# Attention sums stored by head without a transpose, denominators inverted through DRAM, and their product taken per block on GpSimd

## What was changed

In attention the transposes, the reciprocals of the turned bank and the products leave the turn. VectorE's copy of the bank goes to DRAM as it is (128 partitions of 512 numbers for one head: dimension by query). The four rows of denominators are loaded back as 128 partitions of 16, inverted by one small reciprocal two turns later, and stored to `rden_dram`. In the blocks, the load reads the sums by dimension, so that they arrive as `aT` wants them, and reads each row of reciprocals spread over its head's 16 dimensions; GpSimd multiplies the two in two halves, and the T1 transposes and their two copies on ScalarE are gone. The load of a block now waits for the block before to be through W_o. The first block's W_o stands at steps 10 and 11 of the last head (T1 and W_o stood at steps 7 to 10), and its statistics each one step later; the filling of `xs_dram` with zeros moves from the start of the last head to turns 4 and 8. The reciprocals of the last two heads are taken within the first block's work.

```diff
+            def store_sums(m):
+                wait(sp, "o_sb", m + 1)
+                sp.dma_start(sums_dram[m], O_sb[:, m % 2]).then_inc(s_["o_out"], 16)
+
+            def load_denominators(m):
+                wait(sp, "o_out", 16 * (m + 1))
+                if m >= 2:
+                    wait(sp, "rd_sb", m - 1)
+                for c in range(QC):
+                    src = sums_dram[m, STRIP * c + HD:STRIP * c + HD + 1, :].rearrange("o (p f) -> (o p) f", f=S // P)
+                    sp.dma_start(den[c * STRIP:(c + 1) * STRIP, m % 2], src).then_inc(s_["den_in"], 16)
+
+            def store_reciprocals(m):
+                wait(sp, "rd_sb", m + 1)
+                sp.dma_start(rden_dram[m].rearrange("(p f) -> p f", p=P), rden[:, m % 2]).then_inc(s_["rd_out"], 16)
...
-                    if par == 0 and not first:
-                        store_att(it - 1)
+                    if n in (4, 8):
+                        first_block["fill"](sp, n // 4 - 1)
...
+                    if n >= 2:
+                        store_reciprocals(n - 2)
+                    if n >= 1:
+                        store_sums(n - 1)
+                        load_denominators(n - 1)
...
-                nc.vector.tensor_copy(O_sb, ps[:, ACC + par]).then_inc(s_["o_sb"], 1)
-
-            def normalise(m, par):
-                wait(dve, "oT_ps", m + 1)
-                oT = ps[:, ACC + par].rearrange("p (j c d) -> p j c d", j=CT, c=QC)
-                nc.vector.reciprocal(rden, oT[:, :, :, HD]).then_inc(s_["rden_sb"], 1)
...
-                nc.vector.tensor_tensor(dst, oT[:, :, :, 0:HD], rden.unsqueeze(3).to_broadcast([P, CT, QC, HD]),
-                                        ALU.mult).then_inc(s_["att_sb"], 1)
+                if m >= 2:
+                    wait(dve, "o_out", 16 * (m - 1))
+                nc.vector.tensor_copy(O_sb[:, par], ps[:, ACC + par]).then_inc(s_["o_sb"], 1)
+
+            def invert(m):
+                wait(dve, "den_in", 16 * QC * (m + 1))
+                if m >= 2:
+                    wait(dve, "rd_out", 16 * (m - 1))
+                nc.vector.reciprocal(rden[:, m % 2], den[:, m % 2]).then_inc(s_["rd_sb"], 1)
...
-                        if s == 5 and not (first and par == 0):
-                            normalise(n - 1, 1 - par)
+                        if s == 0 and n >= 2:
+                            invert(n - 2)
...
-                        if s == 4 and not (first and par == 0):
-                            transposes(n - 1, 1 - par)
...
-                            if s == 7:
-                                wait(pe, "att_sb", n)
+                            if s == 10:
+                                wait(pe, "o_sb", n)
                                 first_block["constants"](pe)
-                            if 7 <= s < 11:
-                                first_block["router"](pe, 0, first_block["T1"] + s - 7)
+                            if 10 <= s < 12:
+                                first_block["router"](pe, 0, first_block["Y"] + s - 10)
...
+    def load_sums(sp, m):
+        need(sp, r_ps, turn[(m - 1, Y + 1)] + 1 if m else 0)
+        if m == 4:
+            sp.wait_ge(*after["scaled"])
+        b, c = divmod(m, QC)
+        for k in range(KD):
+            heads = slice(b * H + k * (H // KD), b * H + (k + 1) * (H // KD))
+            sp.dma_start(aT[:, k], sums_dram[heads, STRIP * c:STRIP * c + HD, :]).then_inc(a_in, 16)
+            src = rden_dram[heads, c * CH:(c + 1) * CH].unsqueeze(1).to_broadcast([H // KD, HD, CH])
+            sp.dma_start(scale_in[:, k], src).then_inc(a_in, 16)
+
+    def scale(pool, r):
+        pool.wait_ge(a_in, 64 * (r + 1))
+        for k in range(KD):
+            i_ = nc.gpsimd.tensor_tensor(aT[:, k], aT[:, k], scale_in[:, k], ALU.mult)
+        i_.then_inc(at_sb, 1)
...
-        if use == Y:
+        if use == Y and by_rows:
+            pe.wait_ge(at_sb, r + 1)
+        elif use == Y:
             copied(pe, r, T1 + 1)
...
             for what, n, *at in ORDER:
-                if what == "S1":
+                if what == "T1" and by_rows:
+                    scale(pool, n)
+                elif what == "S1":
                     first_factors(pool, n)
```

More of the change, by code:

```diff
@@ L78, in emit @@
         attn_dram = dram("attn_dram", [T, D])
+        sums_dram = dram("sums_dram", [B * H, P, CH])
+        rden_dram = dram("rden_dram", [B * H, S])
         halves_dram = nc.dram_tensor("halves_dram", [4, B * H, HD, 2, S], F32, kind="Internal").ap()
@@ L87, in emit @@
         late_keys = prologue(**common)
-        layer(**common, attend=attention, late_keys=late_keys)
+        layer(**common, attend=attention, by_rows=True, late_keys=late_keys, sums_dram=sums_dram, rden_dram=rden_dram)
         flags = small[:, FLAGS:FLAGS + B * H // 2 + 1].bitcast(I32)
@@ L97, in emit @@
             prologue_shifted(**common)
-            layer(**common, attend=attention_shifted)
+            layer(**common, attend=attention_shifted, by_rows=False, sums_dram=None, rden_dram=None)
 def carve(t, at, *shape):
@@ L450, in prologue, with attention @@
     return late_keys
-def attention(nc, sem, ident, xT, V_all, decay, small, w_qk, w_unit, K_st, Q_st, work, ps, attn_dram, halves_dram, first_block, late_keys, **_):
+def attention(nc, sem, ident, xT, V_all, decay, small, w_qk, w_unit, K_st, Q_st, work, ps, halves_dram, first_block, late_keys, sums_dram, rden_dram, **_):
     probs = carve(work, 0, 3, S)
     Vg = carve(work, 10240, 2, KT, STRIP)
-    O_sb = carve(work, 11264, CH)
-    att = carve(work, 11776, KT, 2 * HD)
+    O_sb = carve(work, 11264, 2, CH)
     split = carve(work, 12288, 2, CH)
@@ L461, in attention @@
     wide = wide_mask(small)
-    rden = carve(small, 256, CT, QC)
+    den = carve(small, 256, 2, S // P)
+    rden = carve(small, 288, 2, S // P)
     bound = carve(small, 928, 2)
@@ L469, in attention @@
     ACC = 6
-    names = ("vg w proj_ps proj_free prep_link prep_sb sc_ps masked exp_done pv_done o_sb oT_ps rden_sb att_sb far_read far_sq far_sb").split()
+    names = ("vg w proj_ps proj_free prep_link prep_sb sc_ps masked exp_done pv_done o_sb rd_sb far_read far_sq far_sb").split()
     s_ = {n: sem("a_" + n) for n in names}
-    s_.update(att_out=sem("a_att_out"), stk0=sem("a_stk0"), stk1=sem("a_stk1"), out0=sem("a_out0"), out1=sem("a_out1"))
+    s_.update(o_out=sem("a_o_out"), den_in=sem("a_den_in"), rd_out=sem("a_rd_out"), stk0=sem("a_stk0"), stk1=sem("a_stk1"), out0=sem("a_out0"), out1=sem("a_out1"))
     bd_all, bd_link, flag = sem("a_bd_all"), sem("a_bd_link"), sem("a_flag")
@@ L565, in pair @@
                         load_halves(sp, K_st, Q_st, halves_dram, n + 1, 1 - par, s_[f"stk{1 - par}"])
-                    if par == 0 and not first:
-                        store_att(it - 1)
+                    if n in (4, 8):
+                        first_block["fill"](sp, n // 4 - 1)
                     if end:
-                        wait(sp, "att_out", 16 * H // 2)
+                        wait(sp, "o_out", 16 * H)
+                        wait(sp, "rd_out", 16 * H)
                         wait(sp, "w", NPAIR - PPU)
@@ L573, in pair @@
                         first_block["sync"](sp)
+                    if n >= 2:
[3 more added lines that the diff above has]
+                        load_denominators(n - 1)
+                    if end:
                         wait(sp, "sc_ps", n * NHALF)
@@ L583, in _ @@
             first_block["weights"](sp, 1)
-            store_att(NPAIR - 1)
+            store_sums(B * H - 1)
         @block.gpsimd
@@ L588, in _ @@
             first_block["gpsimd_start"](pool)
-            prime(pool, "vg", "w", "att_out", "stk0", "stk1", "out0", "out1", "far_sq", "far_sb")
+            prime(pool, "vg", "w", "o_out", "den_in", "rd_out", "stk0", "stk1", "out0", "out1", "far_sq", "far_sb")
             def values(m, par):
@@ L627, in pair @@
                         nc.gpsimd.partition_all_reduce(bound_all, bound, P, bass.bass_isa.ReduceOp.max).then_inc(bd_all, 1)
+                        first_block["scale"](pool, 0)
                         first_block["first_factors"](pool, 0)
@@ L634, in _ @@
             first_block["vector_start"](dve)
-            prime(dve, *"proj_free prep_link prep_sb masked o_sb rden_sb att_sb far_read".split())
+            prime(dve, *"proj_free prep_link prep_sb masked o_sb rd_sb far_read".split())
             def mask(turn, n, s, kt):
@@ L710, in pair @@
                                 set_flag()
+                            if s == 12:
                                 first_block["constants"](dve)
-                            if s == 11:
                                 first_block["first_statistics"](dve, 0)
-                            if s == 12:
+                            if s == 13:
                                 first_block["first_norm"](dve, 0)
-                            if s == 13:
+                            if s == 14:
```

(88 more changed lines are left out.)

## The program it belongs to

```python
# x: (2, 2048, 256), 16 heads of 16 dimensions, 16 routed experts of width 64, top 2, 2 shared experts of width 128
h = layernorm(x)
q, k, v = h @ W_q, h @ W_k, h @ W_v
latent = (k + v) @ W_down_kv
k_rec, v_rec = heads(latent @ W_up_k), heads(latent @ W_up_v)
scores = heads(q) @ k_rec.T / sqrt(256) * exp(-0.01 * |t - t'|)
out = softmax(scores) @ v_rec            # per head: 2048 x 16
x = x + layernorm(merge(out) @ W_o)
f = layernorm(x)
x = x + layernorm(shared_experts(f) + top2_routed_experts(f))
```

## The kernel as it stood

| | |
|---|---|
| time, median of 3 runs | 1386.06 us (1385.41 to 1390.76) |
| the profiled execution's own time | 1379.74 us |
| its span in the trace | 1378.0 us |
| TensorE busy (matmul) | 1261.4 us, 92% |
| ScalarE busy | 1051.9 us, 76% |
| VectorE busy | 727.7 us, 53% |
| GpSimd busy | 635.4 us, 46% |
| DMA | 211.89 MB, mean 154 GB/s |

### One profiled run, no edit

The page is one execution under the profiler, slowest core; times in us unless marked ns, Lnnn a source line. Parts: engine busy times, 40 slices in busy tenths (PEclk is TensorE's granted clock), DMA queues, the critical chain, the costliest instruction groups (busy, mean ns, idle before and its releaser), DMA issues. The chain is left out here.

```text
span 1378.0 us, 23838 instructions
## 1 busy us (share of the span) xinstructions
PE 1261.4 (92%) x8112; PEld 516.9 (38%) x8113; DVE 727.7 (53%) x1948; ACT 1051.9 (76%) x1419; POOL 635.4 (46%) x745
## 2 busy tenths in 40 slices
PE   7999999999999999999999999999978868789871
PEld 5722232322332222232322222232345546657540
DVE  5644545455454554545455444444235576676664
ACT  4579898898989989898898999999944434534532
POOL 3535454444544445454444555454104544324574
PEclk9999999999999999999999999999989988899996
DMA  7966676556766556676556764576942235558842
GB/s 210 307 163 155 161 151 161 119 136 159 156 161 128 153 131 157 162 150 160 122 133 160 157 127 100 120 145 131 256 100 99 85 112 168 165 176 244 254 124 92
DMA packets 141006, 211.89 MB, mean 154 GB/s; under 512 B 56848, under 2 KB 102544, under 8 KB 132624
## 3 DMA queue, kind: packets, MB, share of 16 engines
q1 hardware_dynamic: 133456, 192.27, 56.4%
q0 software_dynamic: 6144, 16.79, 3.8%
q10 hardware_dynamic: 1280, 1.25, 0.3%
HBM read 147.32 MB, written 67.11 MB: 156 GB/s over the span
## 5 line engine op out<-in xcount | busy, mean ns | idle before, releaser
L843 ACT ACTIVATE work<-ps 128x1024 f32<-128x1024 f32 (+1 forms) x1024 | 858.1, 932 | 80.8 <-DVE ps L641 37.3
L766 PE MATMUL ps<-work 128*32 128x512 f32 x4096 | 547.5, 607 | 1.1
L607 POOL TENSOR_TENSOR work<-work 128x512 f32<-128x512 f32 x248 | 258.3, 1042 | 380.1 <-DVE work L649 378.5
L754 PE MATMUL ps<-Q_st,K_st 64*128 64x512 f32 x2048 | 385.8, 451 | 10.0 <-POOLq L597 4.7
L754 PEld LDWEIGHTS ps<-Q_st,K_st 64*128 64x128 f32 x2048 | 166.0, 184 | 428.3 <-ACT work L843 373.0
L641 DVE TENSOR_TENSOR ps<-ps,small 128x256 f32<-128x256 f32 (+1 forms) x512 | 184.5, 360 | 252.7 <-PE ps L754 252.5
L649 DVE TENSOR_SCALAR work<-ps 128x512 f32<-128x512 f32 x248 | 171.1, 690 | 227.8 <-PE ps L754 227.8
L609 POOL TENSOR_SCALAR work<-work 128x512 f32<-128x512 f32 x248 | 163.8, 660 | 21.7
L766 PEld LDWEIGHTS ps<-work 128*32 128x32 f32 x4096 | 81.8, 108 | 172.9 <-issue 161.2
L2203 POOL DMA_INDIRECT xs_dram<-part,decay x64 | 67.0, 1046 | 58.6 <-DMA xs_dram<-part,decay 27.2
L2221 POOL DMA_INDIRECT xT<-y_dram,decay x64 | 65.8, 1028 | 58.7 <-DMA xT<-y_dram,decay 30.6
(11 more groups left out here) (187 smaller groups left out, 1128.3 us busy)
## 6 DMA issues: line engine op xcount, KB each, us to landing
K_st<-halves_dram SPq DMA_DIRECT2D x248, 256.0 KB, 6.0
Q_st<-halves_dram SPq DMA_DIRECT2D x248, 128.0 KB, 6.3
halves_dram<-work SPq DMA_DIRECT2D x56, 512.0 KB, 3.9
work<-xs_dram SPq DMA_DIRECT2D x96, 128.0 KB
y_dram<-work SPq DMA_DIRECT2D x48, 256.0 KB
work<-in_L_attn_x SPq DMA_DIRECT2D x16, 512.0 KB, 4.2
halves_dram<-K_st SPq DMA_DIRECT2D x8, 512.0 KB, 4.4
attn_dram<-work SPq DMA_DIRECT2D x16, 256.0 KB, 7.1
```

The source lines that it names most:

```text
L607: nc.gpsimd.tensor_tensor(p, p, p, ALU.mult).then_inc(s_["far_sq"], 1)
L754: m = nc.tensor.matmul(ps[:, half_of(turn, s, k) + c % 2], K_st[tile, par, a, kt * P:(kt + 1) * P], Q_st[tile, par, a, half * CH:(half + 1 ...
L766: m = nc.tensor.matmul(ps[STRIP * c:STRIP * (c + 1), ACC + par], Vg[:, par, kt], probs[:, probs_of(turn, s), chunk(c)], start=s == 0, stop ...
L843: nc.scalar.activation(probs[:, probs_of(turn, s), chunks[0] * CH:(chunks[-1] + 1) * CH], src, ACT.Exp, scale=SCALE).then_inc(s_["exp_done ...
```

## Forecast, written ahead of the run

The prediction took ScalarE's exponentials to bound attention. Its terms, 14.6 + 3 + 2 + 3 - 3.5 - 1 = 18 us saved, gave 1368 us, 8 times in 10 between 1357 and 1381.

## Timing with the edit

Run time went up by 1.2%.

| | before | after |
|---|---|---|
| time, median | 1385.74 us (four runs) | 1404.18 us (1399.45 to 1405.38, four runs) |
| ratio | | 1.0121, 95% interval 1.0091 to 1.0152 |
| the profiled execution's own time | 1379.74 us | 1399.45 us |
| span in the trace | 1378.0 us | 1394.1 us |

The change made the kernel slower by 1.2%, 17 us by the ratio and 18 us by the medians. Each trace is one execution: that of the kernel before took 1379.74 us, about 6 us less than its median, and that of the changed kernel 1399.45 us, about 5 us less than its median, so differences of a few us between two traces show little.

The account below looks back on a forecast made before the run.

Parts of the forecast that it names:

- Attention: In attention: transposes leave every turn, so ScalarE's gap behind them closes, 31 turns x 0.47 = 14.6 us gained.
- The hand-over to block 1: Between attention and W_o of block 1: the T1 transposes and copies in front of it go, 3 us saved.
- The product on GpSimd: In seven blocks: two products of about 1.04 us ahead of the scatters, 0.5 us a block, 3.5 us lost.
- The blocks' gain: In the other six blocks: copies costing 1.1 us leave ScalarE, perhaps half on the chain, 3 us saved.
- The other side: Late loads and GpSimd's queued products delay seven blocks by 3 us each, attention gives 5 us: 1402 us; slower 0.06.

## Review

### Why the prediction was wrong

The prediction was 1368 us, with faster at 0.86; the kernel took 1404.18 us against 1385.74 us before (ratio 1.0121).

**Main cause.** W_o of a block had to wait for an instruction that stands in GpSimd's in-order list behind scatters of an earlier block, and those wait for that block's routing (the choice of experts, which gives the row numbers). Before, TensorE had no tie to that list at this point. A clear of one column (0.11 us) at that place in the kernel before, with W_o waiting for it, cost 1.43% (1.09 to 1.76), about 20 us, by itself; the changed kernel with the product moved ahead of those scatters took 0.9909 of the time before (0.9873 to 0.9945) where the change took 1.0121.

**Attention: right.** The prediction counted 31 gaps of 0.47 us, 14.6 us, from the transposes in each head, and 1 us more for the last head and its end. In the trace after, ScalarE runs 261 exponentials in 218.53 us without a gap, and the logits of block 0 start 17.2 us earlier (1000.39 us, 1017.59 before). The store, the four small loads and the second reciprocal cost nothing that can be seen there.

**The hand-over to block 1: right.** Counted: 3 us from the transposes and copies in front of its W_o. W_o of block 1 started at 1005.29 us after, 1025.00 before: 19.7 us earlier, 2.5 more than the logits of block 0.

**The product on GpSimd: the step that failed.** It was counted as two pieces of 1.04 us ahead of the scatters, 0.5 us for each of seven blocks, 3.5 us: the prediction priced what the product would hold up behind it, and not what stood in front of it. In blocks 2 to 7 the product started within 0.03 us of the end of a scatter in front of it, and W_o waited for the product: 26.3 us in seven waits, of which only 2.9 us, in block 1, stayed with the product moved ahead. A piece took 1.27 us, but this isn't where the error lay. With the product left out the time from the logits of block 0 to those of block 7 was 182.7 us, with the product moved ahead 183.6 us: its length costs 0.9 us by these traces, and 4.5 us by the two medians (1373.28 and 1377.74 us), whose ratios to the kernel before have overlapping intervals. Where the change put it, that time was 212.5 us, against 178.3 us before. What had to be asked was not how long the instruction is but what stands in front of it in its engine's list, what that waits for, and who waits behind it. The trace before the change showed it: in six of the eight blocks the first scatter waited 2.35 to 6.55 us for VectorE's row numbers, and the scatters together 27.2 us for transfers.

**The clock: not counted at all.** TensorE waited 26.3 us in seven waits for the product, and its granted clock fell, from 0.94 to 0.79 of full speed between 1060 and 1120 us. In front of W_o of block 4 TensorE did nothing from 1082 to 1087 us, and the clock stood at 0.50, its lower level (1.2 GHz); before, it was 1.00 (2.4 GHz) while that W_o ran. The 16 matmuls of W_o of this block took 3.70 us before and 5.74 us after; after, they took 5.4 to 6.6 us in every block from 1 to 7, as before only in block 1 (6.50 us). A wait does this by itself: in the kernel before, with its transposes and with nothing but the clear of one column added, the clock stood at 0.50 in the wait in front of W_o of block 4, and the 16 matmuls took 6.00 us. Eight transposes of the identity in front of the wait, which nothing uses, brought the time of the whole changed kernel from 1.0121 to 1.0018 of the time before. With the product moved ahead they brought nothing (0.9957 with them, 0.9909 without), and a matmul of W_o took 379 ns in the median, as before. So the lower clock of W_o was a result of the wait and made each wait dearer. The Trainium skill, "TensorE: Matmul & The Clock Gate", in "Part 1: The HAM clock gate", tells of two states, 1.2 GHz when the array has been idle and 2.4 GHz when it has been busy. The traces agree with the Trainium skill here: the granted clock of 0.50 while TensorE waits, and a matmul of W_o of 379 ns in the median before and 634 ns after.

**How the lost time divides.** From the logits of block 0 to those of block 7 the changed kernel took 34.3 us more than the kernel before (212.5 against 178.3 us). By single traces, and so roughly: TensorE waited 26.3 us for the product, and the matmuls of W_o were busy 12.3 us longer (41.9 against 29.6 us). The two make 38.6 us, so other things took some 4 us less. The clear of one column in the kernel before makes this time 198.2 us, 19.9 more than 178.3, with 12.6 us of waits and 9.1 us more of W_o. The changed kernel with the idle transposes has 202.7 us; of the 9.8 us between this and 212.5, the matmuls of W_o give 9.5 us. So the place alone brings a wait and a lower clock together. How the 14.3 us between 198.2 and 212.5 divide among the product's length, the changed load and the missing transposes isn't shown. The load has a share: with it moved behind W_o in SyncE's list, and nothing else, the changed kernel went from 1.0121 to 1.0050 of the time before, about 10 us, while its trace has 209.8 us here, 2.7 less.

**The blocks' gain: not seen.** 3 us were counted for the copies that left ScalarE in six blocks. Even with the product moved ahead the time from the logits of block 0 to those of block 7 was 183.6 us, 5.3 us more than before. The product isn't the reason (182.7 us without it). A wait of 9.5 us of TensorE for the expert rows is in that trace, and none in that of the kernel before. With the load of the sums moved behind W_o in SyncE's list, and the product left where the change put it, such a wait had vanished, and the kernel took 1.0050 of the time before in place of 1.0121. That makes the changed load the likely owner, but the two moves together weren't tried, and 5 us is no more than executions of one kernel differ by (1370.47 to 1378.10 us with the product moved ahead), so what these 5 us are stays open.

**The other side.** The prediction's case against itself named late loads and the product in GpSimd's queue, 3 us a block and 1402 us, and joined it to a gain of only a third in attention. It had the queue right as a place to lose time. Its 1402 us came close by luck: the loss in the blocks was larger, 34.3 us and not 21, and attention gave its full gain. Late loads were not the main part: with the load moved, TensorE still waited 26.1 us for the product.

### What to carry to other kernels

Before work is moved to an engine that has time to spare, read its list around the new place: an in-order engine at 46% busy can still be late at every turn, if the instruction in front waits for something else. Put a small product right behind the last thing that its own inputs need, not where the work that it replaces stood on another engine. A clear of one column with a semaphore at the intended place, in the old kernel, prices the place before anything is built (20 us here).

### What was not expected of the hardware

That a wait of TensorE is paid more than once: of the loss of 18 us, eight idle transposes per block gave back about 14 (1.0121 to 1.0018), although a wait for GpSimd remained (15.2 us in four waits, 26.3 us in seven without them). And GpSimd's product of 128x512 took 1.27 us a piece in the blocks, 1.04 us for the squares of the same shape in attention, which read one tile twice. The Trainium skill, "GPSIMD Engine Reference", in "3.1 Elementwise — side-by-side cycle accounting", gives about 2.6 cycles for an element of a two-input operation. By the 1.2 GHz that the same page of the Trainium skill gives for GpSimd, that is an estimate of 1.11 us for 512 elements, and the traces have one time below and one above it.
